# Attention A's second half in a new order on all engines, and the expert biases as products of 128 rows

### What does this kernel compute?

```python
x = _layernorm(x + attn_A(x, Wq, Wk, Wv, Wo))
a = _attention(_layernorm(x, ln1_w, ln1_b), wq, bq, wk, bk, wv, bv, wo, bo)
h = x + a
m = _moe(_layernorm(h, ln2_w, ln2_b), w_gate, we1, be1, we2, be2)
x = _layernorm(x + (h + m))
# in _moe:
hmid = gelu(einsum('td,edi->tei', x, we1) + be1)
eout = einsum('tei,eid->ted', hmid, we2) + be2
out = einsum('te,ted->td', comb, eout)
```

### What was edited?

In attention A the copy of tile 0's head outputs by ScalarE comes after exponential 5 (it was 7). TensorE transposes the heads of tile 0 before it starts tile 0's sum from x, and turns tile 1 to tokens and transposes its heads before it transposes tile 0's normalised x. One product of 512 columns on a tile that nobody reads is added between those two (`keep_warm`), and tile 1's output projection comes ahead of all value products of attention B. VectorE divides tile 1 before the last step of tile 0's layernorm. ScalarE makes the four unit matrices side by side and one of the two high parts of `ht`, both of which VectorE made; the `split_high` calls have other places. The biases of the experts, which were products of one row of ones with one row, are products of the 128x128 unit matrix with the biases, which stand on all 128 partitions.

```diff
-ROWS, NROWS = layout(("bo", C), ("be2", E * C), ("ones", P))
+ROWS, NROWS = layout(("bo", C), ("be2", E * C))
...
+                def split_ht_high(tile):
+
+                    affine(tile, "ln1", xt_bank[tile], xt_psum, ht_act)
+                    act.wait_ge(ht_act, 2 * tile + 1)
+                    act.activation(ht_hi[:, 0, tokens(tile)], xt_bank[tile][0][:, P:2 * P], ACT.Copy).then_inc(ht_act, 1)
...
                 for c in ACT_EARLY[0]:
                     split_high(c)
+                act.wait_ge(ident_in, 16)
+                act.activation(ident4.rearrange("p (i n) -> p i n", n=P), ident.unsqueeze(1).broadcast_to([P, GH, P]), ACT.Copy)\
+                   .then_inc(ident_done_a, 1)
...
                     if m == OH0_AT:
                         copy_ot_heads(0)
-                        for c in ACT_MID:
-                            split_high(c)
                     if m == OT0_AT:
                         copy_ot(0)
                 copy_ot_heads(1)
-                act.wait_ge(cols_in, 16)
-                affine(0, "ln1", xt_bank[0], xt_psum, ht_act)
-                copy_x1(0)
                 for c in ACT_LATE[0]:
                     split_high(c)
                 copy_ot(1)
+                act.wait_ge(cols_in, 16)
+                split_ht_high(0)
+                copy_x1(0)
                 for c in ACT_LATE[1]:
                     split_high(c)
-                for b in range(V0_EARLY):
-                    copy_v(0, b)
-                affine(1, "ln1", xt_bank[1], xt_psum, ht_act)
+                copy_v(0, 0)
+                for c in ACT_LATE[2]:
+                    split_high(c)
+                copy_v(0, 1)
+                split_ht_high(1)
+                copy_v(0, 2)
                 copy_x1(1)
-                for b in range(V0_EARLY, VBLOCKS):
-                    copy_v(0, b)
-                for c in ACT_LATE[2]:
+                for c in ACT_LATE[3]:
+                    split_high(c)
+                copy_v(0, 3)
+                for c in ACT_LATE[4]:
                     split_high(c)
...
-                    for k, done in ((1, ht_dve), (0, ht_act)):
-                        dve.wait_ge(done, tile + 1)
-                        dve.tensor_copy(ht_hi[:, k, tok], xt_bank[tile][k][:, P:2 * P]).then_inc(ht_hi_done, 1)
-                    for n, k in enumerate((1, 0)):
-                        dve.wait_ge(ht_hi_done, KC * tile + n + 1)
+                    dve.wait_ge(ht_dve, 2 * tile + 1)
+                    dve.tensor_copy(ht_hi[:, 1, tok], xt_bank[tile][1][:, P:2 * P]).then_inc(ht_dve, 1)
+                    for k, done, n in ((1, ht_dve, 2 * tile + 2), (0, ht_act, 2 * tile + 2)):
+                        dve.wait_ge(done, n)
                         dve.tensor_tensor(ht_lo[:, k, tok], xt_bank[tile][k][:, P:2 * P], ht_hi[:, k, tok].bitcast(F32), ALU.subtract)\
...
-                dve.wait_ge(ident_in, 16)
-                dve.tensor_copy(ident4.rearrange("p (i n) -> p i n", n=P), ident.unsqueeze(1).broadcast_to([P, GH, P]))\
-                   .then_inc(mask_done_a, 1)
...
                 for n in range(LN_COUNT):
+                    if n == LN_COUNT - 1:
+                        normalise_a(1)
                     layernorms_a(0, n)
                 split_ht(0)
-                normalise_a(1)
...
-                            pe.wait_ge(mask_done_a, TT + 1)
+                            pe.wait_ge(mask_done_a, TT)
+                            pe.wait_ge(ident_done_a, 1)
...
-                    pe.matmul(b[:, 0:n * C], ones, row("be2", e, n * C)[0:1], start=True, stop=False, skip_group_check=True)
+                    pe.matmul(b[:, 0:n * C], ident, row("be2", e, n * C), start=True, stop=False, skip_group_check=True)
...
                 scores_less_max(range(8, 12))
+                transpose_heads(0)
                 start_from_x(0)
-                transpose_heads(0)
                 weigh_groups(1, 0, (0, 1))
                 project_out_a(0)
                 weigh_groups(1, 0, (2, 3))
                 weigh_groups(1, 1, range(0, 4))
-                transpose_x1(0)
                 start_from_x(1)
                 transpose_to_tokens(1)
-                project_v(0, 0, (0,))
+                keep_warm(o_bank, 2 * T)
                 transpose_heads(1)
-                project_v(0, 0, (1,))
+                transpose_x1(0)
                 project_out_a(1)
-                for b in range(1, V0_EARLY):
-                    project_v(0, b)
+                project_v(0, 0)
+                project_v(0, 1)
+                project_v(0, 2, (0,))
                 transpose_x1(1)
-                for b in range(V0_EARLY, VBLOCKS):
-                    project_v(0, b)
+                project_v(0, 2, (1,))
+                project_v(0, 3)
...
-ACT_EARLY, ACT_AT = [range(0, 3), range(3, 6), range(6, 10)], {3: (10,), 11: range(13, 17)}
-ACT_MID, ACT_LATE = range(11, 13), [range(17, 18), range(18, 20), range(20, 24)]
-OH0_AT, OT0_AT, SHIFT0_AT = 7, 8, 5
-V0_EARLY = 3
```

More of the change, by code:

```diff
@@ L271, in build @@
         k_done_a, q_dve_a, q_act_a, v_done_a = sem("k_done_a"), sem("q_dve_a"), sem("q_act_a"), sem("v_done_a")
-        zeroed_a, mask_done_a = sem("zeroed_a"), sem("mask_done_a")
+        zeroed_a, mask_done_a, ident_done_a = sem("zeroed_a"), sem("mask_done_a"), sem("ident_done_a")
         scores_a, masked_a, max_psum_a, shifted_a = sem("scores_a"), sem("masked_a"), sem("max_psum_a"), sem("shifted_a")
@@ L279, in build @@
         ln_done = {n: sem(f"ln_{n}_done") for n in "axho"}
-        xt_psum, ht_act, ht_dve, ht_hi_done, ht_lo_done = (
-            sem(n) for n in ("xt_psum", "ht_act", "ht_dve", "ht_hi_done", "ht_lo_done"))
+        xt_psum, ht_act, ht_dve, ht_lo_done = (
+            sem(n) for n in ("xt_psum", "ht_act", "ht_dve", "ht_lo_done"))
         v_proj, v_done = sem("v_proj"), sem("v_done")
@@ L315, in row @@
             return rows[:, a:a + n]
-        ones = row("ones", n=P)[0:1]
         def strip_col(i):
@@ L1284 @@
 X_AFTER, COLS_AFTER = 11, 13
-ACT_EARLY, ACT_AT = [range(0, 3), range(3, 6), range(6, 10)], {3: (10,), 11: range(13, 17)}
-ACT_MID, ACT_LATE = range(11, 13), [range(17, 18), range(18, 20), range(20, 24)]
-OH0_AT, OT0_AT, SHIFT0_AT = 7, 8, 5
-V0_EARLY = 3
+ACT_EARLY, ACT_AT = [range(0, 2), range(2, 6), range(6, 11)], {3: (11,), 7: (12,), 11: (13,)}
+ACT_LATE = [range(14, 16), range(16, 18), range(18, 20), range(20, 21), range(21, 24)]
+OH0_AT, OT0_AT, SHIFT0_AT = 5, 8, 5
 V1_AT = [-1, 3, 12, 13]
@@ L1361 @@
         "cols": np.concatenate([params[name] for name in COLS], axis=1),
-        "rows": np.broadcast_to(np.concatenate([f["bo"], f["be2"].reshape(-1), np.ones(P, f["bo"].dtype)])[None, :],
+        "rows": np.broadcast_to(np.concatenate([f["bo"], f["be2"].reshape(-1)])[None, :],
                                 (P, NROWS)),
```

### What did one profiled run look like?

One profiled execution on the slowest core, in us unless ns is written; L12 is line 12 of the kernel. 1 busy time (PEld: TensorE's weight loads), 2 busy tenths in 40 slices (PEclk: granted clock), 3 DMA queues, 4 the chain that ended last, 5 costly groups with the idle time before them and its releaser, 6 DMA issues.

```text
span 151.8 us, 2974 instructions; the slowest of 8 cores (148.4 to 151.8 us)
## 1 busy us (share of the span) xinstructions
PE 136.6 (90%) x926; PEld 107.0 (70%) x926; DVE 97.6 (64%) x389; ACT 84.0 (55%) x247; POOL 76.4 (50%) x96
## 2 busy tenths in 40 slices
PE   6999999885989897998999998999999999899930
PEld 3486753324858787888998886678879987679920
DVE  1044971157074968869888988768973636766873
ACT  3047538793538115366654869767675545865600
POOL 3039993659423998968977795143533113100000
PEclk9999999998699999999999999999999999959997
DMA  4999889746650540000000003990000000000001
GB/s 109 203 275 322 176 241 269 257 117 181 167 137 8 144 132 0 0 4 0 2 4 0 2 0 117 230 378 24 4 2 0 4 0 0 2 0 4 29 8 35
DMA packets 6768, 13.61 MB, mean 90 GB/s; under 512 B 864, under 2 KB 1760, under 8 KB 6496
## 3 DMA queue, kind: packets, MB, share of 16 engines
q1 hardware_dynamic: 6320, 13.02, 30.2%
q10 hardware_dynamic: 432, 0.39, 1.1%
HBM read 13.15 MB, written 0.26 MB: 88 GB/s over the span
## 4 chain that ended last, share of the span: by engine, by line
PE 69%; DVE 12%; DMA 6%; ACT 5%; issue 4%; SPq 1%; DVEq 0%; ACTq 0%
PE s_bank L1080 8%; DMA stage<-w_b_dram 6%; PE t_bank L1091 4%; DVE qk_ring L692 4%; PE qk_bank L117 4%; PE y_bank L1176 4%; PE o_bank L1110 3%; PE y_bank L117 3%; PE y_bank L119 3%; PE y_bank L1110 3%; PE y_bank L118 3%; PE qk_bank L118 3%; PE qk_bank L119 3%; PE v_bank L1155 2%; PE qk_bank L1155 2%
## 5 line engine op out<-in xcount | busy, mean ns | idle before, releaser
L391 POOL TENSOR_TENSOR w_lo<-stage,w_hi 128x512 fp32r<-128x512 f32 x24 | 30.0, 1275 | 21.2 <-ACT w_hi L447 21.0
L405 POOL TENSOR_TENSOR arena<-arena,rows_b 128x256 f32<-128x256 f32 x16 | 9.8, 612 | 22.1 <-DVE rows_b L715 22.1
L512 ACT ACTIVATE pt_b<-t_bank 128x128 f32<-128x128 f32 (+1 forms) x32 | 10.5, 328 | 15.8 <-PE t_bank L1091 15.7
L703 DVE CUSTOM_DVE_ANT_0 arena<-s_bank,consts 128x128 f32<-128x128 f32 (+1 forms) x32 | 11.3, 354 | 10.8 <-issue 5.3
L489 ACT ACTIVATE arena<-arena,rows_b 128x128 f32<-128x128 f32 (+1 forms) x32 | 14.5, 453 | 5.2 <-DVE rows_b L709 5.0
L416 POOL TENSOR_TENSOR rot<-qk_ring 128x384 f32<-128x384 f32 x16 | 16.2, 1010 | 0.0
L398 POOL TENSOR_TENSOR w_lo<-stage,w_hi 128x256 fp32r<-128x256 f32 x16 | 11.8, 735 | 7.1 <-ACT w_hi L454 7.1
L447 ACT ACTIVATE w_hi<-stage 128x512 fp32r<-128x512 f32 x24 | 13.8, 632 | 1.9 <-DMA stage<-w_b_dram 1.9
L692 DVE SCALAR_TENSOR_TENSOR qk_ring<-qk_bank,cols,consts 128x256 f32<-128x256 f32 x32 | 13.2, 476 | 2.1 <-PE qk_bank L119 2.1
L692 DVE SCALAR_TENSOR_TENSOR qk_ring<-v_bank,cols,consts 128x256 f32<-128x256 f32 x32 | 13.2, 476 | 0.0
L1091 PE MATMUL t_bank<-consts,arena 128*128 128x128 f32 x48 | 11.4, 293 | 0.6 <-ACT arena L496 0.5
(11 more groups left out here) (257 smaller groups left out, 397.1 us busy)
## 6 DMA issues: line engine op xcount, KB each, us to landing
stage<-w_b_dram SPq DMA_DIRECT2D x32, 256.0 KB, 4.7
arena<-w_moe_dram SPq DMA_DIRECT2D x2, 1024.0 KB, 11.0
qk_ring<-rows_dram SPq DMA_DIRECT2D x1, 704.0 KB, 5.8
consts<-consts_dram SPq DMA_DIRECT2D x1, 456.0 KB, 6.8
arena<-xt_dram SPq DMA_DIRECT2D x1, 256.0 KB, 4.0
arena<-w_a_dram SPq DMA_DIRECT2D x1, 256.0 KB, 5.9
xs<-x_dram SPq DMA_DIRECT2D x1, 256.0 KB, 5.4
arena<-w_out_a_dram SPq DMA_DIRECT2D x1, 256.0 KB, 6.7
```

What stands on the lines that cost most here:

```text
L391: pool.tensor_tensor(w_lo[:, region(c)], stage[c % NSTAGE][:, :], w_hi[:, region(c)].bitcast(F32), ALU.subtract).then_inc(w_lo_done, 1)
L703: dve.tensor_tensor_reduce(probs_b[:, i, 0:n], s_bank[j % 2][:, 0:n], mask_b[:, keys(tile)], 1.0, MASKED, ALU.add, ALU.max, row_max_b[:, i ...
```

### How long did it take before?

| | before |
|---|---|
| time, median of 3 runs | 153.88 us (153.83 to 154.01) |
| the profiled execution, its own time | 153.61 us |
| its span on the slowest core (core 7) | 151.8 us |
| spans of the 8 cores | 148.4 (core 2) to 151.8 us (core 7) |
| mean granted TensorE clock of a core | 0.970 to 0.995 |
| busy: TensorE, VectorE, ScalarE, GpSimd | 90%, 64%, 55%, 50% |

### What happened to the run time?

The kernel now needs 3.0% less time.

| | before | after |
|---|---|---|
| time, median | 153.86 us (153.57 to 154.01) | 149.19 us (149.02 to 149.31) |
| ratio of the times | | 0.9703, 95% interval 0.9685 to 0.9722 |
| the profiled execution, its own time | 153.61 us | 149.02 us |
| its span on the slowest core | 151.8 us (core 7) | 147.2 us (core 3) |
| spans of the 8 cores | 148.4 to 151.8 us | 146.0 to 147.2 us |

The kernel is 4.7 us faster. It has 2 more TensorE products and 0.9 us less TensorE work by the profile.

A forecast was written before the change was run, and what follows sets the result against it. TensorE's fixed order and its clock were taken to set the time where the change acts. For core 7, 2.5 + 1.7 - 0.4 = 3.8 us, less 0.3, gave 3.5 of 153.9: 150.4 us, range 148.2 to 152.3.

The forecast's parts named there:

- The projection of tile 1 moves ahead of the value products: Attention A: projection ends at about 36.6 instead of 41.5 us, layernorm runs under value products, query products at about 43.5.
- the step before it: Attention A: tile 0's transposes should stay near 35.3 us, as VectorE divides tile 1 first but heads are copied earlier.
- 2.5 to 3.5 us earlier on a core whose clock had fallen: Attention B's query products: 2.5 to 3.5 us earlier on core 7, 1.5 to 2 on cores whose clock had not fallen.
- 2.5 us for this place: Attention A up to attention B's query products: the gain of 2.5 us counted in the sum for core 7.
- 1.7 for the end: Last twelve expert products: 4.47 us on core 7 against 2.79 on core 2, 1.7 us for the clock.
- 0.4 for the start: Start of the kernel: making the unit matrices on ScalarE costs up to 0.4 us.
- 0.3 less as the slowest core counts: Whole kernel: 0.3 us off the 3.8 us gain, since the slowest of eight cores counts and one fall is enough.
- Half a microsecond may be lost again in the long loop: The loop: about half a microsecond may be lost again where VectorE and GpSimd hold it up.
- 60% that the clock holds at the end on every core: Expert biases at the end: products of 128 rows should look like work; 60% that the clock holds on every core.
- The other side: Both places: new short waits make the clock fall on most cores, time 154.6 us; slower was given a chance of 0.08.
- The losses named, 0.4 and 1 us: In the slower case: the start loses 0.4 us and tile 0's chain comes a microsecond later.

### Why was the prediction right, and where its terms were off?

The kernel went from 153.9 to 149.2 us; 150.4 was forecast, with 148.2 to 152.3 as the range. The main cause is in two separate places. The new order in attention A starts tile 1's layernorm 4 us earlier on the slowest core (37.6 instead of 41.6 us), and the first query product of attention B comes at 43.6 instead of 46.9 us. And products of 128 rows instead of one row keep TensorE's granted clock at 1.00 ahead of the experts, where twelve products take 2.86 instead of 4.47 us. Each alone, against the kernel before: the order 0.979 of the time (3.2 us), the biases 0.987 (2.0 us), both 0.970 (4.7 us).

- *The projection of tile 1 moves ahead of the value products, its layernorm runs under them, and the query products start near 43.5 us.* The mechanism is right and the time too: 43.63. With one value block put back ahead of the projection alone, the query products started at 46.3 us at full clock. But the step before it was missed, and the hit is in part luck. Tile 0's transposes were forecast to stay at 35.3 us and came at 35.8: VectorE, which now divides tile 1 ahead of the layernorm's last step, first waits 0.39 us for tile 1's token transposes and then divides for 0.63 us, while tile 0's layernorm had begun only 0.39 us earlier. This delay is on the chain, since the value products wait for tile 0's parts. It was made up because the stretch from the transposes to the query products took 7.8 us and not the 8.2 that the forecast comes to. Only the second miss cost nothing: tile 1's projection was forecast to end at 36.6 us and ended at 37.4, but 5.6 us of value products lie between it and the query products, and they hid tile 1's layernorm.
- *2.5 to 3.5 us earlier on a core whose clock had fallen, 1.5 to 2 on the others.* Right: 3.24 on the slowest core. From tile 0's transposes on it is 3.8 us there, 2.3 by the order and 1.5 by the clock that no longer fell near 38 us (at full clock the stretch took 10.1 us before and 7.8 after; on this core it had taken 11.6), less the 0.6 us by which the transposes came later. On cores without a fall the first query product came at 45.5 us before and 43.5 after in the mean, so 2.0 us.
- *The sum took 2.5 us for this place, 1.7 for the end, less 0.4 for the start, and 0.3 less as the slowest core counts.* Here is the mis-sized term. The forecast's own query product, 43.5 instead of 46.87, is 3.4 us, but the sum went with the low end of its range, 2.5, and took 0.4 off that: 2.1. Measured it is 3.24, the start included. The first mask products did come later (10.53 to 11.40 us, 0.6 us in the mean of the cores), and on the chain ScalarE's pass that makes the unit matrices ends right before them; but tile 0's projection ended at 31.4 instead of 31.8 us. Its head outputs are now copied after exponential 5, which fits, though no run tried that alone. The end gave 1.45 instead of 1.7. Nothing needed to be taken off for the slowest core: no core fell any more. What is left, a loss of 0.45 in the loop and a gain of 0.36 behind the experts, nearly cancels.
- *Half a microsecond may be lost again in the long loop, where VectorE and GpSimd hold it up.* The size came by chance. The loop took 85.50 us before and 85.95 after, but on a core whose clock was 0.81 to 0.85 from 46 to 62 us. At full clock it became 0.8 us shorter, 85.55 to 84.7 us: nothing was lost, and 0.8 us were gained that the forecast did not have. With the new biases alone it took 85.2 us and with the new order alone 85.2 us too, so each gives about half. Why the order helps there was not looked into. In a second set of executions of the same kernel, without the 0.81, the time was 148.5 us, close to the low end of the range.
- *60% that the clock holds at the end on every core.* It held at 1.00 on all eight cores in five profiles with products of 128 rows: with the new order twice, with the new order without the added product twice, and with the old order. With one row it fell on five of eight cores in the old order and on two of eight in the new. The spans of the cores lay 3.4 us apart before and 1.2 after.
- *The other side: new short waits make the clock fall on most cores, 154.6 us.* With the change no core fell near 38 us or at the end, even with a new wait of 0.81 us of TensorE when the added product was left out. The losses named, 0.4 and 1 us, do not give the 0.7 by which 154.6 lies above the time before.

TensorE's busy time does not tell the fall at the end apart. From 128 to 132 us it was busy for 3.60 of 4 us on core 7 before, with one-row products at the end of that stretch, and the clock fell; with products of 128 rows in the old order it was busy for 3.72 of 4 us on core 3, and the clock held. The Trainium skill, "TensorE: Matmul & The Clock Gate" (Part 1: The HAM clock gate), says that the clock gate follows how busy TensorE has been. One other fall agrees with it: in the run with the new order alone, one core's TensorE was busy for 0.08 of 2 us while it waited for weights, and the clock was 0.61 in the 2 us behind that.

Still open: why the half clock comes on some cores and not on others with the same instructions. Before the change, core 3 was busy for 0.46 us of 34 to 36 us and fell near 38 us; core 4 was busy for 0.35 us and did not. Open too is what it is about one-row products that lets the clock fall: the runs show that it goes with them, not whether it is their one row or their longer time.

### What carries over to other kernels?

Count what a whole-chip kernel loses to its slowest core: a clock fall that hits only some of the cores is paid by the whole kernel. With one-row biases in the new order it was seen on two of eight cores, and all four executions took 150.0 to 151.9 us, while the eight with 128 rows took 148.5 to 149.3 us. Compare cores from a common event and not from the start: where one core had to wait longer for its weights, the first mask products of two cores lay 2.2 us apart (10.98 and 13.17 us), and everything behind them too. A product of one row looks busy in the profile but let the clock fall here; where the operand is on all partitions already, a full-height product costs no more (0.86 us for two against 1.05). When a serial chain (here a layernorm of 3.4 us) feeds the next stage, issue what starts it ahead of bulk products that can cover it, and judge single steps by when the bulk ends.

### What did the runs show of the hardware?

- A third level of the granted clock: 0.81, neither 1.00 (2.4 GHz) nor 0.50 (1.2 GHz). In the first profile of the kernel after it was on all four cores of one die and two of the other between 46 and 62 us, and cost 1.3 us (86.0 against 84.7 us for the loop). With one value block put back ahead of tile 1's projection it held on cores 2 to 5 from 43 us to the end, and cost 10 us or more (160.1 to 160.4 against 148.6 to 150.1 us); in all four executions of that kernel two to four cores had a mean clock of 0.85 to 0.86. The same Part 1 of the Trainium skill's "TensorE: Matmul & The Clock Gate" describes a limiter that takes a whole die to 13/16 of the clock. The level agrees (0.81); that it takes a whole die is not what these two profiles show, as two cores of a die kept 1.00 beside two at 0.81.
- The added product of 512 columns did not guard the clock: with a wait of 0.81 us in its place no core fell in either of two profiles, and the times were 148.54 us with it and 148.45 us without.
